# A transformer block on one core: both halves of the product of p and v in one turn, on a rebuilt weight preparation

## The chip, the cores and the metric

The kernel runs on 1 core of a Trainium2 chip. Times are device microseconds (us). The profile records one execution; the runs without it give a median. TensorE (PE) multiplies, VectorE (DVE), ScalarE (ACT) and GpSimd (POOL) work on tiles, and SyncE (SP) issues most of the loads. Each engine runs its own list of instructions in order, and engines wait for one another on semaphores.

## The reference

x has 128 sequences of 32 tokens with 512 features: 4,096 rows, which are 32 tiles of 128. For each row the reference computes

```python
w_eff = quantize(weight + delta) + delta        # delta = lora_B @ lora_A * 0.5, four 128-column groups with a scale each
y = x @ w_eff.T
n = layernorm(y)
q, k, v = bitlinear(n, Wq), bitlinear(n, Wk), bitlinear(n, Wv)   # activations to 8 bits, weights to -1, 0, 1
a = softmax(rope(q) @ rope(k).T / 4) @ v        # 32 heads of 16, 8 kv heads, within 32 tokens
x1 = x + bitlinear(a, Wo)
z = x1 @ W.T + 2 * sum_over_top2(gate_e * (x1 @ A_e.T) @ B_e.T)
out = x1 + ffn(rmsnorm(z))                      # silu(g) * u, width 1376, weights and activations to 8 bits by row
```

bitlinear takes the mean absolute value of each weight as its scale. The rows of the FFN weights Wg, Wu (1376 x 512) and Wd (512 x 1376) are each scaled by their largest absolute value and rounded.

## The kernel before

**Preparation.** Before any tile is worked on, the weights are made ready. VectorE forms `delta` from the lora product in PSUM, adds it to `wg`, multiplies by the inverse group scales (a diagonal matrix times ones, on TensorE, spreads the scales: `diag`, `bc_mm`), quantizes, and forms `w_eff` (L643) and its mean, which is subtracted (so y comes out centred for the layernorm). Then VectorE rounds the attention weights to -1, 0, 1 in three passes (L664 to L670), scales the rope tables and builds `lang`. Last come the FFN weights. Wg and Wu pass in 11 chunks of 128 rows through `BUFS` = 3 buffers `gu_f`: SP loads a chunk (`load_rows`), VectorE takes the row maxima and their reciprocals (`scales`, L689), ScalarE multiplies and adds MAGIC, GpSimd subtracts MAGIC into bf16 (`to_bf`, L349), TensorE transposes (L881), ScalarE evicts into `w_gate` and `w_up`. Wd goes the same way in four parts (`d_f`, L897). Seven products of ones and `scale_diag` (L904) spread the row scales to all partitions, and VectorE copies them out (L721). TensorE waits for all of it ahead of its first product of a tile (L924).

**Rounds.** The 32 tiles run in `SLOTS` = 4 slots, 8 tiles each. A tile has 34 stages (`STAGES`), and `TURNS`, a string of slot numbers written by hand, says which slot has its next stage in which turn. Every engine goes through the same turns and does what it has in that stage. So the order on each engine is fixed, and slots are at different stages at the same time. A round is one pass through TURNS. pv0 and pv1 are two stages: the first half of p times v takes the keys of sequences 0 and 2 of the tile, the second those of 1 and 3. They write different columns of the same two banks, and the second half waits on the semaphore of the first (`pv_mm`). ScalarE evicts both halves to `att_T` (L502) in pv1's turn.

What stands between the turns of pv0 and pv1 in a round: in slot 0 norm_g of slot 3 and norm of slot 2 (nothing on TensorE); in slot 1 qk_T of slot 3; in slot 3 hg_T of slot 0; in slot 2 hidden0 and gate_up1 of slot 0 and hg_T of slot 1. Names that the rows use: L474 Square of norm, L730 norm_g, L778 the scaling in att, L525 eviction of hg_T, L538 tanh of the gate, L998 lora product, L940 transpose of k, L375 `k_bd` on GpSimd.

## Time and profile before

| what | value |
|---|---|
| median of 3 runs | 959.3 us (957.78 to 960.17) |
| profiled execution | 960.4 us, its span 958.6 us |
| mean granted TensorE clock | 0.951 |
| busy share PE, DVE, ACT, POOL | 85%, 77%, 53%, 52% |
| chain that ended last | PE 60%, DVE 18%, ACT 9%, POOL 5% |

Busy shares are means over the preparation and the rounds, which differ much; the chain of waits tells which engine each stretch was waiting for.

### The profile page before, as it was taken

To read this page: it belongs to the slowest core of one execution; us is meant where nothing else is said; L and a number is where in the kernel's file an instruction comes from. 1 tells how busy PE (TensorE), PEld (TensorE's weight loads), DVE (VectorE), ACT (ScalarE), POOL (GpSimd) and SP (SyncE) were. 2 spreads that over 40 slices of the span, in tenths; PEclk is the share of its full clock that TensorE was granted. 3 is DMA by queue.
4 is the path that set the end of the run, shared out by engine and by line. 5 is a ranking of instruction groups with operands and counts; after the bars stand their busy time and mean duration, and the time that the engine had idled before them with its cause. 6 is when DMAs were issued, how large, how long until landed. Compare 5 with 4: busy or idle time off the path is not lost.

```text
span 958.6 us, 19640 instructions
## 1 busy us (share of the span) xinstructions
PE 815.6 (85%) x7717; PEld 444.5 (46%) x7789; DVE 733.5 (77%) x1698; ACT 506.4 (53%) x1001; POOL 494.0 (52%) x517
## 2 busy tenths in 40 slices
PE   5203578999899989999899989998999999998995
PEld 1102335554455445544555455444554455445552
DVE  4897439886888778877977698867877788779874
ACT  2027525565556555654656555655555465555563
POOL 3014234467536753576437743574367635764375
PEclk9755589999999999999999999999999999999998
DMA  9017200001100220012000210011001200130001
GB/s 329 27 54 247 97 1 2 1 1 66 67 2 1 67 67 2 1 46 88 2 2 20 81 35 1 1 67 67 2 1 66 67 2 1 34 99 2 2 4 41
DMA packets 20394, 42.32 MB, mean 44 GB/s; under 512 B 2720, under 2 KB 3264, under 8 KB 19792
## 3 DMA queue, kind: packets, MB, share of 16 engines
q1 hardware_dynamic: 19968, 40.21, 12.1%
q8 instruction: 61, 1.00, 0.4%
q0 software_dynamic: 336, 0.88, 0.4%
q14 instruction: 29, 0.24, 0.1%
HBM read 32.69 MB, written 8.39 MB: 43 GB/s over the span
## 4 chain that ended last, share of the span: by engine, by line
PE 60%; DVE 18%; ACT 9%; POOL 5%; issue 4%; DMA 3%; SPq 0%; POOLq 0%; DVEq 0%; ACTq 0%
PE bank L992 11%; PE bank L924 10%; PE bank L1009 9%; PE bank L912 5%; PE bank L1025 5%; PE bank L969 4%; PE bank L989 3%; PE bank L998 3%; PE bank L950 2%; ACT area L538 2%; PE bank L981 2%; DVE area L830 2%; DMA xT<-in_x_T 2%; DVE area L826 1%; ACT area L541 1%
## 5 line engine op out<-in xcount | busy, mean ns | idle before, releaser
L391 POOL TENSOR_TENSOR area<-area,up_s 128x512 f32<-128x512 f32 (+1 forms) x96 | 111.2, 1162 | 118.4 <-DVE area L826 118.0
L395 POOL TENSOR_TENSOR area<-area 128x512 f32<-128x512 f32 (+1 forms) x96 | 111.0, 1160 | 21.2 <-DVE area L830 17.4
L924 PE MATMUL bank<-w_eff,xT 128*128 128x512 f32 x256 | 115.9, 599 | 2.6 <-DMA xT<-in_x_T 1.7
L992 PE MATMUL bank<-w_c,area 128*128 128x512 f32 x256 | 115.1, 592 | 0.0
L538 ACT ACTIVATE area<-area,small 128x512 f32<-128x512 f32 (+1 forms) x96 | 64.9, 676 | 73.7 <-DVE area L826 73.7
L1009 PE MATMUL bank<-w_up,work_bf 128*128 128x512 bf16 (+1 forms) x376 | 89.9, 357 | 4.2 <-DVE area L830 3.5
L1009 PE MATMUL bank<-w_gate,work_bf 128*128 128x512 bf16 (+1 forms) x360 | 85.0, 356 | 6.4 <-ACT work_bf L534 5.5
L830 DVE SCALAR_TENSOR_TENSOR area<-area,bank 128x512 f32<-128x512 f32 (+1 forms) x96 | 60.5, 630 | 32.8 <-ACT area L538 32.8
L1025 PE MATMUL bank<-w_down,area 128*128 128x512 bf16 (+1 forms) x344 | 80.9, 384 | 5.1 <-ACT area L547 4.7
L826 DVE TENSOR_TENSOR area<-bank,gate_s 128x512 f32<-128x512 f32 (+1 forms) x96 | 60.2, 627 | 31.3 <-PE bank L1009 31.1
L372 POOL TENSOR_TENSOR area<-area 128x640 f32<-128x640 f32 x32 | 49.4, 1543 | 54.7 <-DVE area L748 54.7
L924 PEld LDWEIGHTS bank<-w_eff,xT 128*128 128x128 f32 x256 | 47.1, 190 | 58.6 <-issue 48.6
L541 ACT ACTIVATE area<-area,small 128x1376 f32<-128x1376 f32 x32 | 46.2, 1443 | 45.6 <-DVE small L846 45.6
L992 PEld LDWEIGHTS bank<-w_c,area 128*128 128x128 f32 x256 | 46.4, 190 | 45.8 <-issue 45.8
L375 POOL TENSOR_TENSOR area<-area,mask_h 128x512 f32<-128x512 f32 x32 | 33.3, 1039 | 61.3 <-ACT area L492 61.3
L1009 PEld LDWEIGHTS bank<-w_up,work_bf 128*128 128x128 bf16 x384 | 35.6, 98 | 46.7 <-DVE area L830 13.4
L507 ACT ACTIVATE work<-work,small 128x512 f32<-128x512 f32 x32 | 23.1, 722 | 63.3 <-DVE small L785 63.3
L1025 PEld LDWEIGHTS bank<-w_down,area 128*128 128x128 bf16 (+1 forms) x352 | 33.7, 99 | 44.7 <-ACT area L547 6.0
L369 POOL TENSOR_TENSOR work<-work,ln_b 128x512 f32<-128x512 f32 x32 | 40.8, 1274 | 26.3 <-DVE work L730 26.3
L1009 PEld LDWEIGHTS bank<-w_gate,work_bf 128*128 128x128 bf16 x384 | 34.2, 98 | 39.9 <-issue 10.1
L881 PE MATMUL bank<-ident_bf,x 128*128 128x128 bf16 (+1 forms) x88 | 11.1, 308 | 45.1 <-POOL x L349 45.1
L499 ACT ACTIVATE area<-area 128x512 f32<-128x512 f32 x64 | 38.3, 626 | 19.7 <-DVE area L753 19.7
(191 smaller groups left out, 1865.3 us busy)
## 6 DMA issues: line engine op xcount, KB each, us to landing
xT<-in_x_T SPq DMA_DIRECT2D x32, 256.0 KB, 2.8
xt<-in_x_tok SPq DMA_DIRECT2D x32, 256.0 KB, 3.0
out<-work SPq DMA_DIRECT2D x32, 256.0 KB, 2.0
area<-in_ffn_wd SPq DMA_DIRECT2D x4, 688.0 KB, 7.4
area<-in_ffn_wg SPq DMA_DIRECT2D x10, 256.0 KB, 2.6
area<-in_ffn_wu SPq DMA_DIRECT2D x10, 256.0 KB, 2.9
area<-in_w_qkv SPq DMA_DIRECT2D x1, 1536.0 KB, 15.2
consts<-in_consts SPq DMA_DIRECT2D x1, 1034.0 KB, 5.2
```

Of the source, the lines that this page charges most:

```text
L372: nc.gpsimd.tensor_tensor(rope_c[s], rope_c[s], rope_s[s], ALU.add).then_inc(qk.sem[s], 1)
L391: nc.gpsimd.tensor_tensor(hid_u[s][:, lo:hi], hid_g[s][:, lo:hi], up_s[:, lo:hi], ALU.mult).then_inc(hid_ok.sem[s], 1)
L395: nc.gpsimd.tensor_tensor(hid_u[s][:, lo:hi], hid_u[s][:, lo:hi], hid_t[s][:, lo:hi], ALU.mult).then_inc(hid_ok.sem[s], 1)
L538: A(hid_t[s][:, lo:hi], hid_g[s][:, lo:hi], ACT.Tanh, scale=steps[s][:, 11:12]).then_inc(gu_tanh.sem[s], 1)
L541: A(hid_g[s], hid_u[s], ACT.Copy, scale=q_scale[s][:, 3:4], bias=MAGIC + OFF).then_inc(hq.sem[s], 1)
L826: V.tensor_tensor(hid_g[s][:, lo:hi], B[0][:, 0:hi - lo], gate_s[:, lo:hi], ALU.mult).then_inc(gu_sc.sem[s], 1)
L830: V.scalar_tensor_tensor(hid_t[s][:, lo:hi], hid_t[s][:, lo:hi], 1.0, B[1][:, 0:hi - lo], ALU.add, ALU.mult).then_inc(gu_sc.sem[s], 1)
L912: last = TR(dst[:, i * P:(i + 1) * P], src[:, i * P:(i + 1) * P], idn)
L924: last = MM(B[1][:, :], xT[s][:, c, :], w_eff[:, c, :], start=c == 0, stop=c == KC - 1)
L992: MM(B[0][:, :], x1T[s][:, c, :], w_c2[:, c, 0:D], start=c == 0, stop=False)
L1009: last = MM(B[j][:, 0:hi - lo], work_bf[s][:, c, :], wt[:, c, lo:hi], start=c == 0, stop=c == KC - 1)
L1025: last = MM(B[0][:, :], hid_bf[s][0:n, f, :], w_down[0:n, f, :], start=f == 0, stop=f == FC - 1)
```

## The change

In the rounds: TensorE does both halves in pv0's turn, with the wait between them, and nothing in pv1's; ScalarE evicts `att_T` in pv0's turn. TURNS and STAGES stay.

In the preparation:
- lora is loaded ahead of the constants, and an unused part of the constants is not loaded.
- ScalarE evicts `delta`, while VectorE adds it to `wg` straight from PSUM. The second diagonal is a buffer of its own (`diag2`) and built by GpSimd.
- The attention weights are scaled by ScalarE and rounded by GpSimd in two passes that begin at `ste_ok`; ScalarE scales the rope tables and sums the means of `w_eff`, GpSimd adds them.
- Wg and Wu have four buffers (`xw`, which hold xt and work later). GpSimd multiplies by the reciprocal and adds MAGIC + 256 in place, two instructions of 512 columns a chunk; TensorE transposes the low 16 bits, and ScalarE takes off 256 as it evicts. ScalarE's rounding and GpSimd's step to bf16 are gone. Wd goes the same way.
- Loads of Wd stand among the last loads of Wg and Wu. The seven products for the row scales stand between the transposes of Wd, and ScalarE evicts six of them.

```diff
-                if k in ("pv0", "pv1"):
-                    w2 = int(k[2])
+                for w2 in range(2 if k == "pv0" else 0):
                     if w2:
                         pe.wait_ge(pv_mm.sem[s], pv_mm.done(it, 1))
                     else:
...
-                if k == "pv1":
+                if k == "pv0":
                     act.wait_ge(pv_mm.sem[s], pv_mm.done(it))
...
+            def load_rows(c):
+                b, n = c % BUFS, gu_rows[c]
+                if c >= BUFS:
+                    sp.wait_ge(f_T, c - BUFS + 1)
...
+            for c in range(BUFS, FC):
+                load_rows(c)
+                q = c - (FC - KC)
+                if q >= 0:
+                    if q < 2:
+                        sp.wait_ge(w_eff_mid, 1)
+                    else:
+                        sp.wait_ge(cast_ready, 4)
+                    sp.dma_start(d_f[q], d["ffn_wd"][q]).then_inc(ld_d[q], 16)
...
+            pool.wait_ge(ld["consts"], 32)
+            pool.wait_ge(prep, 2)
+            nc.gpsimd.tensor_tensor(diag2.rearrange("p (j n) -> p j n", n=P), rows(ident, KC * KC),
...
+            pool.wait_ge(ste_ok, 1)
+            for j, (src, _) in enumerate(ternary):
+                pool.wait_ge(tern_scale, j + 1)
+                nc.gpsimd.tensor_scalar(src, src, 1.0, MAGIC, ALU.min, ALU.add).then_inc(tern_round, 1)
+            for j, (src, dst) in enumerate(ternary):
+                pool.wait_ge(tern_round, j + 1)
+                nc.gpsimd.tensor_scalar(dst, src, MAGIC - 1.0, -MAGIC, ALU.max, ALU.add).then_inc(cast_ready, 1)
+
+            for c, n in enumerate(gu_rows):
+                pool.wait_ge(f_scale, c + 1)
+                for j in range(2):
+                    r = gu_f[c % BUFS][0:n, j * D:(j + 1) * D]
+                    last = nc.gpsimd.tensor_scalar(r, r, rec_s[0:n, j * FC + c:j * FC + c + 1], MAGIC + OFF, ALU.mult, ALU.add)
+                last.then_inc(f_round, 1)
             for c in range(KC):
-                to_bf(FC + c, c % 2, d_b[c % 2], d_f[c], 2)
+                pool.wait_ge(f_scale, FC + c + 1)
+                nc.gpsimd.tensor_scalar(d_f[c], d_f[c], rec_s[:, 2 * FC + c:2 * FC + c + 1], MAGIC + OFF, ALU.mult, ALU.add).then_inc(f_round, 1)
+                if c == 0:
+                    pool.wait_ge(w_mean_ok, 4)
+                    for i in range(KC):
+                        last = nc.gpsimd.tensor_scalar(w_eff[:, i, :], w_eff[:, i, :], w_mean[:, i:i + 1], 1.0, ALU.add, ALU.mult)
+                    last.then_inc(w_eff_ready, 1)
...
+            act.wait_ge(delta_mm, 1)
+            for c in range(KC):
+                A(delta[:, c * D:(c + 1) * D], psum[c][:, :], ACT.Copy, scale=0.5).then_inc(delta_ok, 1)
...
+            act.wait_ge(w_stats, 1)
+            for j, (src, _) in enumerate(ternary):
+                A(src, src, ACT.Copy, scale=wrecip[:, j:j + 1]).then_inc(tern_scale, 1)
+            for tab in (cos_t, sin_t):
+                A(tab[:, 0:D], tab[:, 0:D], ACT.Copy, scale=wmean[:, 0:1])
+                last = A(tab[:, D:QK], tab[:, D:QK], ACT.Copy, scale=wmean[:, 1:2])
+            last.then_inc(tabs_ok, 1)
+            act.wait_ge(w_eff_mid, 1)
+            for c in range(KC):
+                A(norm[:, c * D:(c + 1) * D], w_eff[:, c, :], ACT.Copy, scale=-1.0 / D, accum_out=w_mean[:, c:c + 1]).then_inc(w_mean_ok, 1)
+
...
+            def out_rows(r):
+                dst, lo, hi = row_parts[r]
+                act.wait_ge(row_mm, r + 1)
+                A(dst[:, lo:hi], psum[ROW_BANKS[r % 2]][:, 0:hi - lo], ACT.Copy, scale=0.5 if dst is gate_s else 1.0).then_inc(row_ev, 1)
...
+                if c < KC - 1:
+                    out_rows(2 * c)
+                    out_rows(2 * c + 1)
...
             dve.wait_ge(delta_mm, 1)
+            dve.wait_ge(ld["w"], 16)
             for c in range(KC):
-                last = V.tensor_scalar(delta[:, c * D:(c + 1) * D], psum[c][:, :], 0.5, None, ALU.mult)
+                dve.wait_ge(delta_ok, c + 1)
+                part = wg[:, c * D:(c + 1) * D]
+                last = V.scalar_tensor_tensor(part, psum[c][:, :], 0.5, part, ALU.mult, ALU.add)
             step(last)
-            dve.wait_ge(ld["w"], 16)
-            step(V.tensor_tensor(wg, wg, delta, ALU.add))
             dve.wait_ge(bc_mm, 1)
...
+            last.then_inc(norm_ok, 1)
+            dve.wait_ge(norm_ok, 1)
...
+            for j, n in enumerate((D * D, D * KV, D * KV, D * D)):
+                last = V.tensor_scalar(wmean[:, j:j + 1], psum[3][:, j:j + 1], 1.0 / n, 1e-5, ALU.mult, ALU.max)
+            step(last)
+            V.reciprocal(wrecip[:, :], wmean[:, :]).then_inc(w_stats, 1)
...
+            dve.wait_ge(w_mean_ok, 4)
...
+                o = 2 * FC + c
+                scales(FC + c, d_f[c], col_s[:, o:o + 1], rec_s[:, o:o + 1])
+                if c == 0:
+                    V.tensor_tensor(dg[:, 0:2 * FC, :], rows(ident, 2 * FC), cols(col_s[:, 0:2 * FC], P), ALU.mult).then_inc(rows_diag, 1)
...
+            pe.wait_ge(diag_ok, 1)
+            for g in range(KC):
+                last = MM(psum[4 + g][:, :], ones, diag[:, g * D:(g + 1) * D], start=True, stop=True)
+            last.then_inc(bc_mm, 1)
+            pe.wait_ge(norm_ok, 1)
+            pe.wait_ge(diag2_ok, 1)
+            for g in range(KC):
+                last = MM(psum[4 + g][:, :], ones, diag2[:, g * D:(g + 1) * D], start=True, stop=True)
+            last.then_inc(bc_mm, 1)
...
+            def scale_rows(r):
+                dst, lo, hi = row_parts[r]
+                pe.wait_ge(rows_diag, 2 if dst is down_s else 1)
+                if r >= 2:
+                    pe.wait_ge(row_ev, r - 1)
+                o = first[id(dst)] * P + lo
+                MM(psum[ROW_BANKS[r % 2]][:, 0:hi - lo], ones, scale_diag[:, o:o + hi - lo], start=True, stop=True).then_inc(row_mm, 1)
...
+                if c < KC - 1:
+                    scale_rows(2 * c)
+                    scale_rows(2 * c + 1)
+            scale_rows(len(row_parts) - 1)
```

**ScalarE behind slot 0's product.** The rows are those of one round, between the softmax of slot 0 and att of slot 0; L502 is the eviction of `att_T`, L474 the Square of norm, and a number behind a name is its slot. Before:

```order
L499 ACTIVATE area<-area 128x512 x2
L474 ACTIVATE area,small3<-bank3 128x512
L474 ACTIVATE area,small2<-bank2 128x512
L502 ACTIVATE area<-bank0 128x2x4x64
L492 ACTIVATE area<-bank1 128x128
L494 ACTIVATE area<-bank1 128x512
L477 ACTIVATE work3<-work3,small3 128x512
L507 ACTIVATE work0<-work0,small0 128x512
```

and now, where L512 is that eviction and L484 the Square:

```order
L509 ACTIVATE area<-area 128x512 x2
L484 ACTIVATE area,small3<-bank3 128x512
L512 ACTIVATE area<-bank0 128x2x4x64
L484 ACTIVATE area,small2<-bank2 128x512
L502 ACTIVATE area<-bank1 128x128
L504 ACTIVATE area<-bank1 128x512
L487 ACTIVATE xw3<-xw3,small3 128x512
L517 ACTIVATE xw0<-xw0,small0 128x512
```

The eviction stands ahead of slot 2's Square instead of behind it.

**TensorE at slot 3's halves.** L981 is slot 1's o product, L969 a half of p times v (x16), L995 the transpose hg_T and L998 the lora product. Before:

```order
L981 MATMUL bank1<-w_o,work_bf1 128x512 x4
L969 MATMUL bank3<-area,v_m 32x4x32 x16
L995 MATMUL bank0<-consts,area 128x128
L969 MATMUL bank3<-area,v_m 32x4x32 x16
L998 MATMUL bank0<-b_c2,area 128x512
L912 MATMUL bank1<-consts,x1_1 128x128 x4
```

and now, with L948 for both halves (x32) and L974 and L977 for hg_T and lora:

```order
L960 MATMUL bank1<-w_o,work_bf1 128x512 x4
L948 MATMUL bank3<-area,v_m 32x4x32 x32
L974 MATMUL bank0<-consts,area 128x128
L977 MATMUL bank0<-b_c2,area 128x512
L892 MATMUL bank1<-consts,x1_1 128x128 x4
```

hg_T stands directly ahead of the lora product that needs its eviction.

**ScalarE in slot 2's turns**, from slot 3's o to att of slot 2; L538 is the tanh of slot 0's gate, L525 the eviction of hg_T. Before:

```order
L514 ACTIVATE x1_3<-bank3,small3 128x512
L538 ACTIVATE area<-area,small0 128x512
L525 ACTIVATE area<-bank1 128x128
L502 ACTIVATE area<-bank2 128x2x4x64
L517 ACTIVATE area<-bank3 128x512
L528 ACTIVATE area,small1<-bank1 128x512
```

and now, with L512 for att_T, L548 for the tanh and L535 for hg_T:

```order
L524 ACTIVATE x1_3<-bank3,small3 128x512
L512 ACTIVATE area<-bank2 128x2x4x64
L548 ACTIVATE area<-area,small0 128x512
L535 ACTIVATE area<-bank1 128x128
L527 ACTIVATE area<-bank3 128x512
L538 ACTIVATE area,small1<-bank1 128x512
```

att_T goes ahead of the second tanh and of hg_T.

## Rows read from the trace of the kernel before

**Rows 1.** Busy time by stretch: window, us per engine (instructions), then TensorE's clock, DMA share, GB/s.
```profile
0.00:120.00 120.00, 43.15 (x173) 23.76 (x173) 83.33 (x130) 43.19 (x73) 27.00 (x37) 0.66 0.43 150
...
300.00:900.00 600.00, 562.33 (x5564) 306.74 (x5614) 476.22 (x1147) 339.53 (x681) 341.57 (x352) 1.00 0.10 33
```

**Rows 2.** Timeline before w_eff: start us, us, engine, line, operation, count, [idle before].
```profile
10.47 2.29 DVE L575 TENSOR_TENSOR area<-consts,sl 128x2048 f32<-128x2048 f32 x1
...
16.66 5.70 PE L868 MATMUL bank<-area,consts 128*128 128x512 f32 x8
...
22.47 2.48 DVE L591 TENSOR_TENSOR area<-area,bank 128x512 f32<-128x512 f32 x4 [0.81 <-PE bank L868]
...
44.38 2.29 DVE L643 TENSOR_TENSOR w_eff<-area 128x2048 f32<-128x2048 f32 x1
```

**Rows 3.** Timeline of the first row chunks, VectorE, GpSimd and SP's queue.
```profile
63.34 1.22 DVE L689 TENSOR_REDUCE f_col<-area 128x2 f32<-128x1024 f32 x1
...
66.42 1.05 POOL L349 TENSOR_SCALAR x<-area 128x1024 bf16<-128x1024 f32 x1 [56.69 <-ACT area L425]
...
67.65 0.35 SPq L285 DMA_DIRECT2D area<-in_ffn_wg  x1
...
70.95 1.22 DVE L689 TENSOR_REDUCE f_col<-area 128x2 f32<-128x1024 f32 x1 [1.56 <-DMA area<-in_ffn_wu]
```

**Rows 4.** Timeline of VectorE and GpSimd near 92 us.
```profile
91.43 3.09 DVE L711 TENSOR_TENSOR area<-consts,col_s 128x2816 f32<-128x2816 f32 x1
...
92.78 2.64 POOL L349 TENSOR_SCALAR x<-area 96x1024 bf16<-96x1024 f32 x1 [1.67 <-ACT area L425]
```

**Rows 5.** DMA issues of the page: count, KB each, us to landing.
```profile
area<-in_ffn_wd SPq DMA_DIRECT2D x4, 688.0 KB, 7.4
```

**Rows 6.** Timeline of TensorE, end of the preparation.
```profile
99.35 1.36 PE L897 MATMUL bank<-ident_bf,area 128*128 128x128 bf16 x11 [3.06 <-POOL area L349]
...
110.75 8.48 PE L904 MATMUL bank<-area,consts 128*128 128x512 f32 x14 [1.61 <-ACT w_down L457]
...
120.02 7.13 PE L924 MATMUL bank<-w_eff,xT 128*128 128x512 f32 x16 [0.78 <-DVE down_s L721]
```

**Rows 7.** Timeline of TensorE and its weight loads, halves of p times v.
```profile
557.79 1.46 PE L969 MATMUL bank<-area,v_m 32*32 32x128 f32 x64
...
558.59 0.40 PEld L969 LDWEIGHTS bank<-area,v_m 32*32 32x32 f32 x32 [0.40 <-PE bank L969]
...
559.19 0.33 PE L940 MATMUL bank<-consts,area 128*128 128x128 f32 x1
...
569.01 0.67 PE L969 MATMUL bank<-area,v_m 32*32 32x128 f32 x32 [0.42 <-DVE area L765]
...
569.61 0.14 PEld L940 LDWEIGHTS bank<-consts,area 128*128 128x128 f32 x1 [0.20 <-POOL area L372]
...
864.68 1.46 PE L969 MATMUL bank<-area,v_m 32*32 32x128 f32 x64
```

**Rows 8.** Timeline of ScalarE and VectorE behind slot 0's product.
```profile
557.90 0.60 ACT L474 ACTIVATE area<-bank 128x512 f32<-128x512 f32 x1 [2.65 <-PE bank L924]
...
559.52 0.75 DVE L730 SCALAR_TENSOR_TENSOR work<-bank,small,ln_g 128x512 f32<-128x512 f32 x1
```

**Rows 9.** Chain that ended last: start us, us, what.
```profile
559.36 0.60 ACT area L502
...
560.71 0.70 DVE work L778
```

**Rows 10.** Timeline of TensorE, slot 0's lora product behind slot 3's halves.
```profile
581.36 1.12 PE L998 MATMUL bank<-b_c,area 128*128 128x512 f32 x2
```

**Rows 11.** Timeline of ScalarE and TensorE near 595 us.
```profile
595.01 0.73 ACT L538 ACTIVATE area<-area,small 128x512 f32<-128x512 f32 x1 [1.39 <-DVE area L826]
...
595.64 0.26 ACT L525 ACTIVATE area<-bank 128x128 f32<-128x128 f32 x1
...
596.24 1.02 PE L998 MATMUL bank<-b_c,area 128*128 128x512 f32 x2
```

More of the change, by code:

```diff
@@ L96, in adaln_attn_ffn_kernel @@
         xT = [sb(f"xT{s}", [P, KC, P]) for s in range(SLOTS)]
-        xt = [sb(f"xt{s}", [P, D]) for s in range(SLOTS)]
-        work = [sb(f"work{s}", [P, D]) for s in range(SLOTS)]
+        xw = [sb(f"xw{s}", [P, 2 * D]) for s in range(SLOTS)]
+        xt = [v[:, 0:D] for v in xw]
+        work = [v[:, D:2 * D] for v in xw]
         work_bf = [sb(f"work_bf{s}", [P, KC, P], bf16) for s in range(SLOTS)]
@@ L318, in _ @@
             sp.wait_ge(delta_mm, 1)
+            sp.wait_ge(f_T, FC)
             rounds(stage)
@@ L591, in _ @@
                 last = V.tensor_tensor(norm[:, c * D:(c + 1) * D], wg[:, c * D:(c + 1) * D], psum[4 + c][:, :], ALU.mult)
-            step(last)
-            V.tensor_tensor(diag3, rows(ident, KC * KC), cols(sl[:, 0:KC * KC], P), ALU.mult).then_inc(diag_ok, 1)
+            last.then_inc(norm_ok, 1)
+            dve.wait_ge(norm_ok, 1)
             step(V.tensor_reduce(cell[:, 0:1], norm, AX.X, ALU.min, apply_absolute_value=True))
@@ L637, in _ @@
             step(V.tensor_tensor(quant, quant, norm, ALU.subtract))
-            step(V.tensor_tensor(quant, quant, norm, ALU.add))
+            V.tensor_tensor(quant, quant, norm, ALU.add).then_inc(ste_ok, 1)
+            dve.wait_ge(ste_ok, 1)
             dve.wait_ge(bc_mm, 2)
@@ L643, in _ @@
             V.tensor_tensor(w_eff.rearrange("p c o -> p (c o)"), quant, delta, ALU.add).then_inc(w_eff_mid, 1)
-            dve.wait_ge(w_eff_mid, 1)
-            step(V.tensor_reduce(w_mean[:, :], w_eff[:, :, :], AX.X, ALU.add))
-            step(V.tensor_scalar(w_mean[:, :], w_mean[:, :], 1.0 / D, None, ALU.mult))
-            for c in range(KC):
-                last = V.tensor_scalar(w_eff[:, c, :], w_eff[:, c, :], w_mean[:, c:c + 1], None, ALU.subtract)
-            last.then_inc(w_eff_ready, 1)
@@ L676, in _ @@
-            step(last)
-            V.tensor_copy(ident_bf[:, :], ident).then_inc(ident_ok, 1)
-            dve.wait_ge(ld["vec"], 64)
-            step(V.tensor_copy(idf[:, :], ids[:, :]))
-            step(V.tensor_tensor(lang[:, :, :], cols(idf[:, :], E), rows(expert_no, NT), ALU.is_equal))
-            step(V.tensor_scalar(lang[:, :, :], lang[:, :, :], 5.0, None, ALU.mult))
-            step(V.memset(col_s[:, :], 0.0))
             gu_cols = col_s[:, 0:2 * FC].rearrange("p (j c) -> p j c", j=2)
+            gu_recs = rec_s[:, 0:2 * FC].rearrange("p (j c) -> p j c", j=2)
@@ L703, in _ @@
-            with dve.Fori(1, FC // BUFS) as i:
-                for b in range(BUFS):
-                    scales_gu(i, b, P)
-            scales_gu(FC // BUFS, 0, P)
-            scales_gu(FC // BUFS, 1, FL)
+            for c, n in enumerate(gu_rows):
+                dve.wait_ge(ld_f[c % BUFS], 32 * (c // BUFS + 1))
+                scales(c, gu_f[c % BUFS][0:n, :].rearrange("p (j n) -> p j n", j=2), gu_cols[0:n, :, c], gu_recs[0:n, :, c])
             dg = scale_diag.rearrange("p (j n) -> p j n", n=P)
-            dve.wait_ge(col_ok, FC)
@@ L718, in _ @@
             V.tensor_tensor(dg[:, 2 * FC:NCH, :], rows(ident, KC), cols(col_s[:, 2 * FC:NCH], P), ALU.mult).then_inc(rows_diag, 1)
[L719 to L721 removed]
+            dve.wait_ge(ld["vec"], 64)
+            step(V.tensor_copy(idf[:, :], ids[:, :]))
+            step(V.tensor_tensor(lang[:, :, :], cols(idf[:, :], E), rows(expert_no, NT), ALU.is_equal))
@@ L860, in _ @@
             last.then_inc(delta_mm, 1)
-            dg = diag
-            for n in range(2):
-                pe.wait_ge(diag_ok, n + 1)
-                if n:
-                    pe.wait_ge(near_col, 1)
-                    TR(psum[0][0:1, 0:P], cell[:, 1:2], ident).then_inc(near_row, 1)
-                for g in range(KC):
-                    last = MM(psum[4 + g][:, :], ones, dg[:, g * D:(g + 1) * D], start=True, stop=True)
-                last.then_inc(bc_mm, 1)
+            pe.wait_ge(diag_ok, 1)
```

203 lines of the change are left out of this document (60 added, 143 removed).

## The prediction

> **What bounds the kernel now.** I read four views in this order: the busy time in stretches, the timeline of the first 120 us, the chain of waits, and the timeline of one round. The reader is to see two kernels in one. In the first 120 us no engine is full: VectorE is busy for 83 of 120 us and TensorE for 43 at a mean granted clock of 0.66; this stretch is a chain of small steps over several engines. From then on TensorE is busy 94% of the time at full clock [rows 1]. Its rounds repeat every 102.3 us: slot 0's product of p and v stands at 557.79 and, three rounds on, at 864.68 [rows 7]. So a microsecond that is put between two instructions of TensorE in a round costs nearly a microsecond, eight times over. A microsecond saved in the preparation counts only if it is on its chain, and counts once.
>
> **The preparation, to w_eff.** VectorE sets it. The diagonal of the first product is ready at 12.76, but TensorE runs the lora product first (its load lay behind the 1 MB of constants) and begins the diagonal's product at 16.66, 5.70 long; VectorE can form norm only at 22.47 [rows 2]. The change loads lora first, so the diagonal's product starts at about 12.8 and ends near 18.4: 4.1 earlier. The second diagonal (2.29, like the first) goes to GpSimd: 2.2 off VectorE's chain. The casts of ident and the four means come in: +0.8. The two passes for delta and wg on VectorE become four fused ones of some 2.5 in total, done by 16.4, so they hide under the product; uncovered they would be late by what they exceed 18.4. w_eff is formed at 44.38+2.29 = 46.67 now [rows 2], and at 46.7-4.1-2.2+0.8 = 41.2 then. The next 16.7 us of VectorE (mean, rounding of the attention weights, tables, lang, until the first row scale at 63.34 [rows 3]) leave it altogether. So VectorE could begin row scales at 41.2.
>
> GpSimd can't follow so soon. It now does the ternary rounding, 2 passes over 5,120 elements, and may begin only at ste_ok, some 2.5+2.3 before w_eff, at 36.4. No row shows it in f32 to f32; the nearest, 1024 elements in 1.05 [rows 3], gives 10.5, to 46.9. Below, the estimate would be nothing less than this one row; above, twice that, if f32 output ran at half rate (57.4). I take the row's rate. A lock comes on top: GpSimd's rounding that began at 92.78 took 2.64 for work of 1.05, and ended 0.9 after VectorE's product of two SBUF operands (91.43 to 94.52) [rows 4]. VectorE's last step for w_eff is such a product, 2.29 long, so I put GpSimd free at 49.2.
> The Trainium skill (SBUF — State Buffer, the rules on the shared port pair) says that a VectorE instruction with two SBUF inputs and a GpSimd instruction that reads SBUF exclude each other for a whole instruction. By it GpSimd would be free at 49.2; without it at 46.9. The row at 92.78 agrees with it.
>
> **The row chunks.** There are eleven; the first four are loaded already. After the first is turned, at 49.2+1.1+1.0 = 51.3, chunk c+4 goes: load released to first scale 3.3 (67.65 to 70.95 in [rows 3]), plus 0.15 for the wait, scale 1.65 (1.22 and two small steps), GpSimd 1.1, transposes 1.0 (eight of eleven in 1.36 [rows 6]): 7.2 us for four chunks, 1.8 each, where three buffers and a longer cycle gave 2.8. The last load is released when chunk 7 is turned, at about 60.7, which gives its scale at 65.8; two of the 688 KB loads of w_down are put ahead of it on SP's queue. At the pace of those loads now (7.4 to landing for four issued together [rows 5], so under 2 each) I add 3.2: 69.0. If they hid wholly, 65.8; if each cost its full 1.9 beside others, 70.
>
> **The end of the preparation.** First w_down scale 71.0 (a reduction of 1376 elements where 1024 take 1.22, 1.64, and the small steps); then VectorE's diagonal product of 3.09 [rows 4] locks GpSimd out until 74.1, so its first rounding (1376 elements at the rate above, 1.4) ends at 75.5. Then TensorE has four times 1.36 for transposes and seven scale products, which take 8.48 today with the clock rising midway [rows 6]; at the lower clock throughout they are twice the 0.445 of a pass at full clock (7.13 for 16), ten of 0.89 and four narrow ones of 0.61, 11.3. That is between 13.9 and 16.7 together, with ScalarE's evictions interleaved. I take 15, since the products now stand between transposes and waits, which gives the clock less to rise on: 90.5. The first product of the rounds then begins at 90.5 instead of 120.02: 29.5 less. It begins today just behind products that had raised the clock [rows 6]; here I charge 1.5 for a lower clock (0 if raised, 3.6 if all of the first product ran at half). **Preparation: -28.**
>
> **The rounds.** The turn of pv0 now holds both halves; the turn order is the same, so everything between the two turns moves behind the second half, and the eviction of att_T moves ahead of it on ScalarE.
> The wait itself: in slot 0 the halves are adjacent already. They take 557.79 to 559.19 = 1.40, a half alone 0.60 (569.01 to 569.61), two of them 1.20; so the wait costs 0.20 [rows 7]. For 24 more pairs alone: 4.8 us. The moved rows cost more, slot by slot:
> Slot 0: TensorE's order stays, but ScalarE's Square for slot 2 (557.90) moves behind the eviction of att_T, which starts at 559.36 whatever is done, because it waits for the second half. The Square starts at 559.86 (0.5 behind), 1.96 later. GpSimd's rstd, and VectorE's scaling L730 1.62 behind the Square, go to 561.48; VectorE's L778 stands behind L730, and can start at 562.14 instead of 560.71 [rows 8]. The eviction and L778 are on the chain that ended last [rows 9]; behind L778 come its row maximum, ScalarE's rounding and att_T on TensorE. +1.43. The next waits of TensorE hang on VectorE's steps behind this chain, so nothing gives it back.
> Slot 3: hg_T goes behind the second half, and its eviction L525 behind that of att_T. The second half starts 0.60 before the lora product's 581.36 [rows 10], at 580.76; a transpose of some 0.25 goes out ahead of it and the 0.20 come in: 580.71. att_T's eviction follows 0.77 later as in slot 0 (558.59 to 559.36 [rows 7, 9]), at 581.48, L525 0.5 behind it, 0.26 long, and with 0.05 to hand over the lora product starts at 582.29: +0.93.
> Slot 2: the second half moves ahead of gate_up1; the tanh L538 goes from 595.01 to 595.81, L525 0.63 behind it and 0.26 long, and the lora product from 596.24 to 596.75 [rows 11]: +0.51.
> Slot 1: the k transpose, GpSimd's k_bd and the scores come 0.8 later, of which about 0.13 shows: +0.13.
> Sum 3.0 a round, times 8: **rounds +24.**
> The Trainium skill (TensorEngine Tiling (Array Packing), Key Properties) says that a change of tiling mode drains TensorE, and joined halves save two such changes in each of 24 pairs. The weight loads bear it out: one follows a half by 0.20 of idle, the second half of a pair by 0.40 [rows 7]. By the rule with the wait hidden the pairs would gain 4.8; by the rows they lose 4.8.
>
> **Sum** against the profiled execution, 960.4 (span 958.6 and 1.8 around it): 960.4-28+24 = 956.4. That execution stands 1.1 above the median of 959.3, so 955.3; I say 955.5. The own range of this case is 950 to 962.
>
> **Rivals.** (1) The moves are absorbed and only the wait counts: 4.8 instead of 24, 936. For it: ScalarE is idle for 2.65 before the Square [rows 8]. Against it: the moved rows sit on the chain. Chance 0.12. (2) Slower: GpSimd becomes the bound of the preparation, with f32 rounding at half rate. Ternary work ends 10.5 later, and each chunk asks 2.2 and each w_down part 2.7 of it; first product at about 103, preparation -15, time 968. It decides from a preparation gain below 20. Chance 0.16. (3) The end of the preparation overlaps better (clock raised early, w_down loads hidden, no lock): first product at 83, time 948. Chance 0.16. (4) The tiling rule's case: the second half waits for nothing measurable and each pair saves the drains, 0.2 a pair; 960.4-28-4.8-1.1 = 926.5. It needs the order change absorbed too. This is what the rule of the Trainium skill cited above would do (TensorEngine Tiling (Array Packing), Key Properties). Chance 0.03. My forecast: 0.53.
>
> **How the numbers follow.** 0.3% is 2.9 us, about what a measurement of this kernel can tell from no change; the bounds are 956.4 and 962.2. The forecast lies close to the first, so of its 0.53 I give 0.27 to faster, 0.20 to same and 0.06 to slower. Rivals 1, 3 and 4 are faster (0.31), rival 2 slower (0.16). Faster 0.58, same 0.20, slower 0.22. The range leaves out rivals 1 and 4 and the end of rival 2: 944 to 966.
>
> **What would show it.** The first product of the rounds near 90.5 (not over 96); the first row scale near 41 and GpSimd's ternary work until 49; rounds of 105.3 instead of 102.3; slot 0's Square behind att_T, with L778's successor 1.4 later against the pair; 1.40 for each pair. The forecast is wrong if the round stays at 103, or if the preparation ends before 84 or after 97.

## The result: slower by 2.8%, and the profile after

The changed kernel takes 985.4 us (median of 4 runs, 983.8 to 992.5) beside 958.5 for the kernel before: ratio 1.028, interval 1.0252 to 1.0309. The prediction said 955.5, range 944 to 966. The profiled execution took 985.04, span 983.1.

Its first question is whether the loss lies in the preparation or in the rounds. Busy time by stretch, in the columns of [rows 1]:

```profile
0.00:120.00 120.00, 42.07 (x182) 22.50 (x183) 75.35 (x89) 38.76 (x73) 73.56 (x55) 0.67 0.43 148
300.00:900.00 600.00, 552.56 (x5277) 301.06 (x5324) 460.13 (x1102) 326.28 (x658) 337.46 (x348) 0.98 0.10 33
```

VectorE does less in the first 120 us than in [rows 1] (75.4 for 83.3), as planned, but GpSimd went from 27.0 to 73.6: 46.6 more, of which the prediction's 10.5 for the ternary rounding and 2.3 for the diagonal explain 13. In the rounds TensorE issues fewer instructions in the same 600 us (5277 for 5564), and its mean granted clock is 0.98 instead of 1.00.

TensorE at the end of the preparation and at slot 0's product of p and v, in its first, fifth and eighth round:

```profile
105.10 1.35 PE L878 MATMUL bank<-ident_bf,area 128*128 128x128 bf16 x11 [3.88 <-POOL area L372]
...
116.38 7.11 PE L904 MATMUL bank<-w_eff,xT 128*128 128x512 f32 x16 [0.90 <-ACT w_down L473]
...
144.00 1.46 PE L948 MATMUL bank<-area,v_m 32*32 32x128 f32 x64
...
566.76 1.46 PE L948 MATMUL bank<-area,v_m 32*32 32x128 f32 x64
...
884.36 1.46 PE L948 MATMUL bank<-area,v_m 32*32 32x128 f32 x64
```

The first product of the rounds begins at 116.38, not at 90.5; before it was 120.02 [rows 6]. So the preparation gave 3.6 and not 28. Seven rounds lie between 144.00 and 884.36, 105.77 each; before they took 102.27 (148.81 to 864.68 [rows 7] in the same way): 3.5 more a round, where 3.0 was predicted. 8 times 3.5 less 3.6 is 24.4, and the spans differ by 24.5. Both halves of the loss are placed by that: the rounds did nearly what was foretold, and the gain that should have paid for them is missing.

**Where the preparation's gain went.** GpSimd in the preparation, from its first pass over the attention weights on (L359 min and add, f32 out; L362 max and add, bf16 out; L368 the rows' rounding, mult and add; L372 w_down's):

```profile
38.20 17.93 POOL L359 TENSOR_SCALAR area<-area 128x2048 f32<-128x2048 f32 x4 [25.18 <-DVE area L656]
56.20 11.08 POOL L362 TENSOR_SCALAR w_qkv<-area 128x2048 bf16<-128x2048 f32 x3
67.36 7.08 POOL L362 TENSOR_SCALAR w_o<-area 128x2048 bf16<-128x2048 f32 x1
74.53 5.37 POOL L368 TENSOR_SCALAR xw<-xw,rec_s 128x512 f32<-128x512 f32 x8
...
100.87 4.17 POOL L372 TENSOR_SCALAR area<-area,rec_s 128x1376 f32<-128x1376 f32 x1 [0.53 <-DVE rec_s L673]
```

The eight instructions take 36.2 us (38.20 to 74.44); the prediction had 10.5. GpSimd's groups by shape (busy us, mean ns of one, idle before) give the rate:

```profile
L359 POOL TENSOR_SCALAR area<-area 128x2048 f32<-128x2048 f32 x2 | 14.2, 7083 | 25.2 <-DVE area L656 25.2
L368 POOL TENSOR_SCALAR xw<-xw,rec_s 128x512 f32<-128x512 f32 x20 | 13.5, 690 | 7.7 <-DVE rec_s L673 7.6
...
L362 POOL TENSOR_SCALAR w_o<-area 128x2048 bf16<-128x2048 f32 x1 | 7.1, 7077 | 0.1
...
L359 POOL TENSOR_SCALAR area<-area 128x512 f32<-128x512 f32 x2 | 3.8, 1908 | 0.0
```

With 512 elements a row and f32 in and out, the pass with min takes 1908 ns and the rows' rounding, with mult, 690. The output's type makes no difference to the slow passes (7083 and 7077).

**VectorE and GpSimd in each other's way.** The start of the kernel, and the stretch around w_eff:

```profile
9.59 5.58 DVE L586 TENSOR_TENSOR area<-consts,sl 128x2048 f32<-128x2048 f32 x1
```
```profile
9.41 3.61 POOL L353 TENSOR_TENSOR w_down<-consts,sl 128x2048 f32<-128x2048 f32 x1 [0.56 <-DVE sl L582]
```
```profile
15.22 5.71 PE L836 MATMUL bank<-area,consts 128*128 128x512 f32 x8 [2.84 <-DVE area L586]
```
```profile
40.66 4.20 DVE L662 TENSOR_TENSOR w_eff<-area 128x2048 f32<-128x2048 f32 x1
...
49.15 7.00 DVE L671 TENSOR_SCALAR col_s<-col_s 128x2 f32<-128x2 f32 x1
```

The diagonal product that took VectorE 2.29 [rows 2] takes 5.58, because GpSimd's own began 0.18 ahead of it and lasted until 13.02. So TensorE's diagonal product starts at 15.22, not at 12.8. Later a step on two numbers per partition takes 7.00, the length of a GpSimd instruction. The prediction had let the lock hold up GpSimd and not VectorE. The Trainium skill (SBUF — State Buffer, SBUF: two separate sides) says that whichever of the two starts first has the pair for its whole instruction and the other is blocked; 13.02+2.29 = 15.31 by that rule, and the trace has the end at 15.17. The product for w_eff doesn't fit that rule: GpSimd's first pass ran from 38.20 to 45.30, the product began at 40.66 and ended at 44.86, so it took 1.91 more than its 2.29 and yet was over before the pass was. The pass was not longer for it (7.10, beside 7.07 for the same pass over w_o's weights).

**Where the rounds' 3.5 arose.** ScalarE, VectorE and TensorE behind slot 0's pair at 566.76 (L484 is the Square, L703 and L751 the steps that were L730 and L778):

```profile
568.33 0.60 ACT L512 ACTIVATE area<-bank 128x512 f32<-128x512 f32 x1 [4.11 <-PE bank L948]
568.82 0.59 ACT L484 ACTIVATE area<-bank 128x512 f32<-128x512 f32 x1
```
```profile
570.43 0.75 DVE L703 SCALAR_TENSOR_TENSOR xw<-bank,small,ln_g 128x512 f32<-128x512 f32 x1 [2.03 <-POOL small L384]
571.10 0.68 DVE L751 TENSOR_TENSOR xw<-bank,small 128x512 f32<-128x512 f32 x1
```
```profile
571.46 1.38 PE L930 MATMUL bank<-area 64*32 64x128 f32 x64 [1.82 <-POOL area L393]
...
579.53 1.23 PE L948 MATMUL bank<-area,v_m 32*32 32x128 f32 x46 [0.56 <-DVE area L738]
...
580.93 0.33 PE L920 MATMUL bank<-consts,area 128*128 128x128 f32 x1
```

Counted from the pair's start, the Square comes at 2.06 (0.11 in [rows 7, 8]), L703 at 3.67 (1.73), L751 at 4.34 (2.92 in [rows 7, 9]): 1.95, 1.94 and 1.42 later, where 1.96, 1.96 and 1.43 were predicted. A pair takes 1.40 in slot 1 too (579.53 to 580.93). The chain that ended last goes the way of this delay, through the Square that was not on it before:

```profile
568.33 0.60 ACT area L512
568.93 0.59 ACT area L484 x2
...
569.58 0.20 POOL small L382
...
571.10 0.69 DVE xw L751
```

### The profile page after: what moved, and what is told of

It is laid out like the page before. It is cut to its first block, busy times and chain, and to the rows that moved or that the text cites. A ratio compares the mean times of both kernels' runs of the same rounds, so it can differ in the third digit from the quotient of the medians.

```text
span 983.1 us, 19508 instructions
## 1 busy us (share of the span) xinstructions
PE 821.6 (84%) x7717; PEld 448.2 (46%) x7789; DVE 724.6 (74%) x1657; ACT 497.9 (51%) x1001; POOL 540.6 (55%) x535
## 4 chain that ended last, share of the span: by engine, by line
PE 56%; DVE 14%; POOL 12%; ACT 10%; issue 4%; DMA 3%; SPq 0%; POOLq 0%; DVEq 0%
PE bank L971 11%; PE bank L904 10%; PE bank L988 8%; PE bank L948 5%; PE bank L1004 4%; PE bank L977 3%; PE bank L968 3%; PE bank L892 3%; PE bank L930 3%; ACT area L548 3%; PE bank L960 2%; DVE area L799 2%; POOL area L359 2%; POOL area L393 2%; DVE area L803 1%
## 5 line engine op out<-in xcount | busy, mean ns | idle before, releaser
L548 ACT ACTIVATE area<-area,small 128x512 f32<-128x512 f32 (+1 forms) x96 | 64.9, 676 | 71.7 <-DVE area L799 71.7
L904 PEld LDWEIGHTS bank<-w_eff,xT 128*128 128x128 f32 x256 | 46.9, 190 | 58.4 <-issue 49.0
L858 PE MATMUL bank<-ident_bf,xw 128*128 128x128 bf16 (+1 forms) x88 | 11.1, 308 | 58.6 <-POOL xw L368 58.6
L517 ACT ACTIVATE xw<-xw,small 128x512 f32<-128x512 f32 x32 | 23.1, 722 | 69.6 <-DVE small L758 69.6
L930 PE MATMUL bank<-area 64*32 64x128 f32 x2048 | 40.0, 288 | 18.3 <-POOL area L393 18.3
L387 POOL TENSOR_TENSOR xw<-xw,ln_b 128x512 f32<-128x512 f32 x32 | 40.6, 1270 | 26.4 <-DVE xw L703 26.4
```

The source lines that it names most:

```text
L548: A(hid_t[s][:, lo:hi], hid_g[s][:, lo:hi], ACT.Tanh, scale=steps[s][:, 11:12]).then_inc(gu_tanh.sem[s], 1)
L904: last = MM(B[1][:, :], xT[s][:, c, :], w_eff[:, c, :], start=c == 0, stop=c == KC - 1)
L930: last = MM(B[j][b * SEQ:(b + 1) * SEQ, r * P:(r + 1) * P], q_T[s][rows_j, q0:q0 + SEQ], k_bd[s][rows_j, b * P:(b + 1) * P], start=True, s ...
```

## The experiments

The theory for all of them: (a) the preparation missed its gain because GpSimd is slow at min and max; (b) the rounds lost 3.5 each to the rows that moved with the joined halves. "Interval" is the distance of slot 0's first and last pair in the trace, divided by 7; it is 102.27 before and 105.77 after. Runs of the kernel before beside them had a median of 960.3 (first four) and 960.6 (the rest).

**1. New preparation, halves in two turns again.** The first line is ScalarE's eviction of att_T, the second TensorE's halves.

```
-                if k == "pv0":
+                if k == "pv1":
-                for w2 in range(2 if k == "pv0" else 0):
+                for w2 in ((int(k[2]),) if k in ("pv0", "pv1") else ()):
```

> The changed kernel's new preparation, with the two halves of the product of p and v (and ScalarE's eviction of att_T) put back into the two turns pv0 and pv1. Theory: joining the halves costs about 3.5 us in each of eight rounds by the rows it moves, and the new preparation is worth only the 3.6 us by which the first product of the rounds is earlier (116.4 instead of 120.0). So the interval between slot 0's pairs falls back from 105.8 to about 102.3 and the time to 985 - 29 = 955 to 957. Rival (the lost time comes from the preparation or from what it leaves behind, such as buffers laid out otherwise): the interval stays near 105.8 and the time near 985. A rival between (the wait alone, 0.20 a pair): 980.

Measured 959.1, ratio 0.9983 (0.9969 to 0.9998). TensorE at the first product, and at slot 0's first and last pair:

```profile
117.03 7.11 PE L904 MATMUL bank<-w_eff,xT 128*128 128x512 f32 x16 [0.90 <-ACT w_down L473]
...
144.71 1.46 PE L948 MATMUL bank<-area,v_m 32*32 32x128 f32 x64
...
860.75 1.46 PE L948 MATMUL bank<-area,v_m 32*32 32x128 f32 x64
```

The interval is 102.29, that of before. All of the rounds' loss is the join; the whole new preparation by itself is worth 1.2 in the time and 3.0 at the first product (117.03 for 120.02).

**2. Old preparation, halves joined.** The kernel before with the two edits above the other way round.

> The kernel before, with its old preparation, and only the two halves joined in pv0's turn, on TensorE and in ScalarE's eviction of att_T. Theory: the whole loss comes from here, interval 102.3 to about 105.8 a round, time 958.5 + 29 = 987; the first product stays at 120.0. Rival (the wait alone, 0.2 for each of 24 pairs): 963. Rival (the loss needs the new preparation): 958.5.

Measured 989.7, ratio 1.0295 (1.0269 to 1.0322), interval 106.10 (149.53 to 892.24). The loss doesn't need the new preparation. Its size, 29, holds; the rival of the wait alone (963) falls. (The profiled execution, 992.7, is the slowest of the four, so its interval stands a little above the changed kernel's.)

**3. Halves joined on TensorE, ScalarE's eviction back in pv1's turn.** Only the first of the two edits of run 1.

> The changed kernel with both halves joined on TensorE, but ScalarE's eviction of att_T back in pv1's turn, behind the Square of slot 2 and the other rows that stand between the two turns. Theory: in slot 0 it is only the place of this eviction that costs, since the halves were adjacent before: its 1.4 to 1.7 a round comes back, and of slot 3 the part that hangs on hg_T's eviction behind att_T's (up to 0.5); the 0.2 of waits and the TensorE rows behind the second half stay. Interval 105.8 to about 103.9, time 985 - 15 = 968 to 972. Rival (the cost is all in TensorE's order): 985, no change. Rival (all of it in the eviction's place): 957.

Measured 972.1, ratio 1.0127 (1.0104 to 1.0149), interval 104.08. 13 us come back by the place of one instruction on an engine that is busy half of the time. The time lies at the upper end of what was expected (968 to 972), the interval 0.2 above the expected 103.9. The section from slot 0's pair to slot 1's is 11.2 again, as before, instead of 12.9. The rest of the round keeps its loss, 1.8 a round: the section from slot 1's pair to slot 3's grows (11.5 for 11.1 in the changed kernel and 10.9 before), the one from slot 3's to slot 2's shrinks (13.3 for 13.6, 12.7 before).

**4. One slot joined at a time.** Each on the kernel of run 1, with the join only where `s` is the slot:

```
+                for w2 in (range(2 if k == "pv0" else 0) if s in (0,) else (int(k[2]),) if k in ("pv0", "pv1") else ()):
+                if k == ("pv0" if s in (0,) else "pv1"):
```

> New preparation, halves in two turns for slots 1, 2 and 3; for slot 0 alone both halves in pv0's turn. TensorE's order is the same with and without it there (the halves were adjacent), so only ScalarE's eviction of att_T moves ahead of the Square for slot 2. Theory: this alone costs slot 0's own term, the section from slot 0's pair to slot 1's goes from 11.2 to 12.8, the interval from 102.3 to 103.8 or 103.9, and the time to 959 + 12 = 971. Rival (eviction order is free, since ScalarE has idle time there): 959. Rival (the terms aren't additive and slot 0's loss shows only with the others): 959 to 963.

> New preparation, joined halves for slot 3 alone: its second half goes ahead of hg_T of the slot next to it, and att_T's eviction ahead of the eviction L525. Theory: the section from slot 3's pair to slot 2's product grows by the 0.93 of the prediction, interval 103.2, time 959 + 7.5 = 966 or 967. Rival (only the wait of 0.2 counts): 961.

> New preparation, joined halves for slot 2 alone: its second half goes ahead of gate_up1 and hg_T, which run 0.8 later. Theory: 0.5 to 0.7 a round, interval 102.8 to 103.0, time 959 + 5 = 963 to 965. Rival (only the wait of 0.2 counts): 961. Rival (what is left in the changed kernel beyond slots 0 and 3 comes from waits for transfers): 959, with the interval at 102.3.

> New preparation, joined halves for slot 1 alone. The k transpose that stood between its halves, and GpSimd's k_bd and the scores behind it, come about 0.8 later, of which the prediction let 0.13 show. Theory: interval 102.4 to 102.5 against 102.29 with all halves split, time 959 to 961, so that the four slots' own costs (2.16, 0.90 and 0.49 a round measured for slots 0, 3 and 2, and this one) add up to about the 3.5 of the changed kernel. Rival (slot 1 gains, and takes back part of what slot 0 loses): interval 101.8 to 102.2, time 956 to 958.

| joined | us | interval | against 102.29 | predicted |
|---|---|---|---|---|
| slot 0 | 975.3 | 104.45 | +2.16 | +1.43 |
| slot 3 | 965.9 | 103.19 | +0.90 | +0.93 |
| slot 2 | 963.8 | 102.78 | +0.49 | +0.51 |
| slot 1 | 960.0 | 102.42 | +0.13 | +0.13 |
| sum | | | +3.68 | +3.00 |
| all four (the changed kernel) | 985.4 | 105.77 | +3.48 | |

Three of the terms came out within 0.03. The four don't add up exactly: in the changed kernel itself the sections from slot 0's pair to slot 1's, on to slot 3's, to slot 2's and back to slot 0's grew by 1.7, 0.2, 0.9 and 0.6, so slot 0 costs less there than by itself. The time for slot 0 alone, 975.3, is 4 above what was expected of that run, and its term 0.73 above the prediction's. Its trace, TensorE and VectorE behind the pair at 564.61, and the granted clock of that stretch (the third number from a row's end) in this run and in run 1:

```profile
569.31 1.16 PE L930 MATMUL bank<-area 64*32 64x128 f32 x64 [1.83 <-POOL area L393]
...
571.67 0.61 PE L892 MATMUL bank<-ident_bf,xw 128*128 128x128 bf16 x4 [0.87 <-ACT xw L517]
572.16 1.89 PE L913 MATMUL bank<-w_qkv,work_bf 128*128 128x512 bf16 x4
```
```profile
574.75 0.88 DVE L719 SCALAR_TENSOR_TENSOR area<-bank,small,consts 128x640 f32<-128x640 f32 x1 [0.48 <-PE bank L915]
```
```profile
570.00:577.80 7.80, 6.22 (x64) 3.12 (x47) 7.18 (x18) 5.31 (x10) 1.67 (x2) 0.78 0.01 3
```
```profile
559.00:565.00 6.00, 4.45 (x35) 2.23 (x41) 5.93 (x14) 4.79 (x10) 1.25 (x1) 1.00 0.02 4
```

TensorE now idles 1.83 ahead of the scores and 0.87 ahead of the second set of transposes (0.63 and 0.65 in run 1). Behind these gaps the clock of the stretch is 0.78 where it was 1.00, part of it at the lower level, four products of L913 take 1.89 instead of 1.04, and VectorE waits 0.48 for them. In the changed kernel the stretch from 572 to 579.5 stands at 0.77. So a lower clock comes with the delay of 1.4, and a second delay with the lower clock.

Two rounds of one trace price the two apart. The kernel of run 5 below also has all halves joined. In its eighth round the gaps are the same, 1.82 and 0.87, and the clock stayed at full:

```profile
865.48 1.47 PE L948 MATMUL bank<-area,v_m 32*32 32x128 f32 x64
...
870.18 1.16 PE L930 MATMUL bank<-area 64*32 64x128 f32 x64 [1.82 <-POOL area L393]
...
872.54 0.40 PE L892 MATMUL bank<-ident_bf,xw 128*128 128x128 bf16 x4 [0.87 <-ACT xw L517]
...
878.11 1.46 PE L948 MATMUL bank<-area,v_m 32*32 32x128 f32 x64 [0.42 <-DVE area L738]
```

Busy time of that section in the seventh and the eighth round, with the clock third from the end:

```profile
758.62:771.98 13.36, 9.49 (x169) 5.63 (x169) 10.41 (x25) 7.74 (x16) 4.64 (x6) 0.87 0.01 1
865.48:878.11 12.63, 8.56 (x170) 5.03 (x170) 9.91 (x24) 7.63 (x16) 4.21 (x6) 1.00 0.01 2
```

The mean granted clock from 865.48 to 878.11 is 1.00, and that section takes 12.63, which is 1.42 more than the 11.21 of split halves: the prediction's term. In the seventh round, with the same two gaps, it is 0.87 from 758.62 to 771.98, and the section takes 13.36, 0.73 more. So 1.42 is the price of the place of the eviction and 0.73 that of the clock. What decided between the two rounds is not shown.

**5. GpSimd without min and max.**

```
-                nc.gpsimd.tensor_scalar(src, src, 1.0, MAGIC, ALU.min, ALU.add)
+                nc.gpsimd.tensor_scalar(src, src, 1.0, MAGIC, ALU.mult, ALU.add)
-                nc.gpsimd.tensor_scalar(dst, src, MAGIC - 1.0, -MAGIC, ALU.max, ALU.add)
+                nc.gpsimd.tensor_scalar(dst, src, 1.0, -MAGIC, ALU.mult, ALU.add)
```

> The changed kernel with the clamp left out of GpSimd's rounding of the attention weights to -1, 0 and 1: min and max by a constant become a multiplication by 1.0, so weights of large magnitude are rounded to more than 1 and the output isn't the reference's; the number, size, types and order of the instructions stay. Theory: GpSimd is slow at min and max themselves (about 3.5 ns per element of a row, where mult and add take 1.0 to 1.35), so the eight instructions fall from 36.2 us together to between 10.5 and 14, they end near 50 instead of 74.4, the first product of the rounds comes near 92 to 94 instead of 116.4, and the time is 985 - 23 = 960 to 964. Rival (f32 output, the strided views, or the port shared with VectorE make them slow): they keep their 36 us, and the time stays at 985. Rival (the first pass is slow by its f32 output, only the second by max): about 18 to 20 us come off one pass only, first product near 105.

The kernel leaves out the clamp, so weights of large magnitude are rounded to more than 1, and its output isn't the reference's; it only serves to time the passes. Measured 964.3, ratio 1.0041 (1.0026 to 1.0056). GpSimd's passes, then TensorE's first product:

```profile
39.13 6.97 POOL L359 TENSOR_SCALAR area<-area 128x2048 f32<-128x2048 f32 x4 [26.16 <-DVE area L656]
46.06 3.06 POOL L362 TENSOR_SCALAR w_qkv<-area 128x2048 bf16<-128x2048 f32 x3
49.09 1.89 POOL L362 TENSOR_SCALAR w_o<-area 128x2048 bf16<-128x2048 f32 x1
```
```profile
93.50 7.10 PE L904 MATMUL bank<-w_eff,xT 128*128 128x512 f32 x16 [0.90 <-ACT w_down L473]
```

The same eight instructions take 11.9 instead of 36.2 and end at 50.98, and the first product comes 22.9 earlier, 3 from the predicted 90.5. One of 2048 elements into bf16 falls from 7.08 to 1.89. One of 512 takes 0.62 into f32 and 0.61 into bf16. In the 11.9 lies a wait of the kind that the prediction had foreseen: the pass over w_o's weights that began at 42.16, beside VectorE's product for w_eff (41.58 to 44.34), took 3.93 where the other f32 pass of its size took 1.90. The type of the output, the views and the port are as they were, so they are not the cause.

**6. The clamp behind the addition.** `ALU.add, ALU.min` and `ALU.add, ALU.max`, with the constants to match.

> The changed kernel; in GpSimd's two passes over the attention weights the clamp stands behind the addition (add, then min; add, then max) instead of ahead of it. The result is the same. Theory: min and max are slow on GpSimd wherever they stand, so the passes keep about 36 us, the first product of the rounds stays at about 116 and the time at 985. Rival (only a min or max in the first place is slow, or the multiplication by 1.0 is what makes the other form fast): 12 to 14 us, first product at about 93, time 962 to 965.

Measured 988.8, ratio 1.029 (1.0262 to 1.0319):

```profile
38.18 17.93 POOL L359 TENSOR_SCALAR area<-area 128x2048 f32<-128x2048 f32 x4 [25.18 <-DVE area L656]
56.10 10.85 POOL L362 TENSOR_SCALAR w_qkv<-area 128x2048 bf16<-128x2048 f32 x3
```

17.93 again. It is the operation, wherever it stands.

**7. The clamp on VectorE, halves split.** ScalarE adds the constant as it scales, VectorE clamps behind the fourth row scale, GpSimd subtracts behind the fourth chunk:

```
-                A(src, src, ACT.Copy, scale=wrecip[:, j:j + 1]).then_inc(tern_scale, 1)
+                A(src, src, ACT.Copy, scale=wrecip[:, j:j + 1], bias=MAGIC).then_inc(tern_scale, 1)
...
+                        V.tensor_scalar(src, src, MAGIC + 1.0, MAGIC - 1.0, ALU.min, ALU.max).then_inc(tern_round, 1)
...
+                        nc.gpsimd.tensor_scalar(dst, src, 1.0, -MAGIC, ALU.mult, ALU.add).then_inc(cast_ready, 1)
```

> New preparation with split halves, and the clamp taken off GpSimd: ScalarE adds the rounding constant in the pass that scales the attention weights, VectorE clamps them in one pass (min, max) behind the first four row scales, and GpSimd subtracts the constant into bf16 behind the first four chunks. The computation is whole. Theory: GpSimd can turn to the first row chunk at about 46.5 (its scale) instead of 74.5, the first product of the rounds comes at about 88 to 91 instead of 116.4, and the time is 959 - 26 = 930 to 935, below both kernels. Rival (with GpSimd free the loads of the weight rows and of w_down bound the preparation): first product at 93 to 95, as where the clamp was left out with GpSimd's two passes kept, time 936 to 938. Rival (VectorE's clamp holds up the row scales): 98, 941.

Measured 933.5, ratio 0.9722 (0.9704 to 0.9741). VectorE's clamp, and its ninth and tenth row scales:

```profile
50.43 3.42 DVE L678 TENSOR_SCALAR area<-area 128x2048 f32<-128x2048 f32 x4
...
64.98 1.22 DVE L666 TENSOR_REDUCE col_s<-xw 128x2 f32<-128x1024 f32 x1 [1.48 <-DMA xw<-in_ffn_wu]
...
71.76 1.22 DVE L666 TENSOR_REDUCE col_s<-xw 128x2 f32<-128x1024 f32 x1 [5.16 <-DMA xw<-in_ffn_wu]
```

VectorE's min and max take 3.42, where they made GpSimd's two passes 24.3 longer (36.2 for 11.9). The time is the theory's, but the first product stands at 94.08, the rival's: with GpSimd free it is the loads that bind.

**8. The first two loads of w_down ahead of the fifth chunk's, the other two behind the last chunk's.**

```
+            sp.wait_ge(w_eff_mid, 1)
+            for q in range(2):
+                sp.dma_start(d_f[q], d["ffn_wd"][q]).then_inc(ld_d[q], 16)
             for c in range(BUFS, FC):
                 load_rows(c)
+            sp.wait_ge(cast_ready, 4)
+            for q in range(2, KC):
+                sp.dma_start(d_f[q], d["ffn_wd"][q]).then_inc(ld_d[q], 16)
```

> The kernel with split halves and the clamp on VectorE, with one thing more: the two loads of w_down that need only w_eff's middle step are issued before the fifth chunk's loads instead of between the last ones, and the other two behind the last chunk's. Theory: what kept the first product at 94.1 there is the queue of loads (chunk 9's scale waited 5.2 us for its rows, behind a load of w_down that waited for the cast); the last row scale comes at about 69 instead of 76, the first product at 87 to 89, time 933.5 - 6 = 926 to 929. Rival (the early loads of w_down take the bandwidth from chunks 4 and 5 and it comes out even): 932 to 934.

Measured 928.9, ratio 0.9671 (0.9649 to 0.9693), first product at 88.75. The theory holds, in the trace and in the time.

**9. The two diagonal products one behind the other.** On top of run 8, GpSimd waits for `diag_ok` instead of `prep`.

> As the run with the early w_down loads, and GpSimd's second diagonal product waits until VectorE's first diagonal is done, so that the two products of two SBUF operands don't meet. Theory: VectorE's product takes 2.3 instead of 5.58 and TensorE's diagonal product starts at 12.4 instead of 15.2, so norm, w_eff and the first product of the rounds come 2.8 earlier: time 2 to 3 below that run. Rival (the time is lost again behind it, in the loads or because GpSimd's product then stands in VectorE's way): no difference.

Measured 927.5, ratio 0.9647 (0.9622 to 0.9671). VectorE's and TensorE's diagonal products, and the first product of the rounds:

```profile
9.67 2.29 DVE L582 TENSOR_TENSOR area<-consts,sl 128x2048 f32<-128x2048 f32 x1
...
12.58 3.22 DVE L588 TENSOR_SCALAR cbk<-cbk,cbx 128x128 f32<-128x128 f32 x1
```
```profile
12.02 5.06 PE L836 MATMUL bank<-area,consts 128*128 128x512 f32 x8 [0.23 <-DVE area L582]
...
86.31 7.10 PE L904 MATMUL bank<-w_eff,xT 128*128 128x512 f32 x16 [0.90 <-ACT w_down L469]
```

VectorE's product is back at 2.29, TensorE's begins 3.4 earlier than in run 8, and the first product 2.4 earlier. The medians differ by 1.4 and the runs' ranges touch (928.7 to 930.2, 923.5 to 928.8), so the time only leans to the theory; the trace shows it. This is the fastest kernel of the study, 33 us below the kernel before that ran beside it (960.6), with the halves split.

## Why the prediction was wrong, step by step

**The term that failed** is GpSimd's ternary rounding, "1024 elements in 1.05, gives 10.5, to 46.9", with its upper bound of "twice that". It measured 36.2, to 74.44. The row it was taken from had the right engine, size and input but another operation (mult, add). The range was built on a wrong reason for slowness, f32 output: run 5 shows one of 2048 elements at 1.89 with mult and 7.08 with max, and the same time for f32 and bf16 out (0.62 and 0.61 for 512), and run 6 that the order doesn't matter. The bounds should have allowed for the operation.

The rest of the preparation, from the prediction's numbers to the trace's:

| step | predicted | measured |
|---|---|---|
| diagonal's product starts | 12.8 | 15.22 |
| w_eff | 41.2 | 44.86 |
| GpSimd free of the attention weights | 49.2 | 74.44 |
| from there to the end of w_down's first rounding | 26.3 | 30.6 |
| from there to the first product | 15 | 11.3 |
| first product of the rounds | 90.5 | 116.38 |

25.2 of the 25.9 us missed lie there: 25.7 by the rate, 1.8 by a later start (38.20 for 36.4), less 2.3 for a lock that didn't hold GpSimd up. Without min and max, in run 5, the first product came 22.9 earlier. The lock that was foreseen at one place (it was to end GpSimd's work late) was missed at the other, where GpSimd starts first and VectorE is the one blocked: 2.4 at the diagonal, which is what made GpSimd start late, and 1.9 in w_eff's own product (4.20 for 2.29), which was hidden behind GpSimd. The chunks were 4.3 too short: four chunks took 9.1 (GpSimd at 82.21 and 91.26) and not 7.2, with VectorE waiting for loads ahead of most row scales. The end was 3.7 too long: scale products and transposes overlapped and the clock rose, and the 1.5 charged for a lower clock in the first product didn't come (7.11 for 16, as 7.13 in [rows 6]).

**Preparation, -28:** wrong, -3.6. **Rounds, +24:** right in mechanism, +28 in size; slots 3, 2 and 1 are confirmed to 0.03 each, slot 0 is right up to L751 (1.42, and 1.42 for its whole section in the one round that kept full clock) and too small by what a lower clock adds, 0.3 in the changed kernel and 0.7 where slot 0 is joined alone.

**The rivals.** Absorbed moves (936) are refuted by run 1 and run 2, and the tiling rule's gain too: joined halves took 1.40 a pair in slots 0, 1 and 3 (slot 2's row is as long as theirs, 1.46), 0.20 more than two apart, whatever they save in mode changes. "GpSimd becomes the bound" (968) named the right engine and the right place, by its own sign (a gain of the preparation below 20) it is the one that came, and it had 0.16; its reason and its size were wrong, and with its price of 10.5 instead of 25.2 it also ended too low. "The end of the preparation overlaps better" (948) came in part: 3.7 less from w_down's first rounding on. Its other condition, no lock, did not: that rounding took 4.17 beside VectorE's product, and the next three 1.54 each. In the forecast a gain of 28 and a loss of 24 stood against each other: an error in either could turn the sign, and the chance for slower, 0.22, was too small for that.

## What to carry to other kernels

When work moves to another engine, price it from a row of that engine with the same operation, not only the same size and types; if no row has it, let the bound be a multiple, and ask what the whole forecast becomes there. In a loop that fills its engine, list what moves between the two places of a joined step on every engine in its queue: here the place of one eviction on ScalarE cost 13 us, and the order of TensorE's own rows another 13 (972.1 for 959.1). And when a large gain and a large loss come with one edit, they are worth separating: the split halves on a repaired preparation give 927.5, where the two as they came gave 985.4.
